# Products with the identity into an unused bank, at the beginning of stages and in the tiles of the narrow attentions

**Profiler page.** The page is one execution under the profiler, slowest core; times in us unless marked ns, Lnnn a source line. Parts: engine busy times, 40 slices in busy tenths (PEclk is TensorE's granted clock), DMA queues, the critical chain, the costliest instruction groups (busy, mean ns, idle before and its releaser), DMA issues. The chain is left out here.

```text
span 1320.5 us, 16894 instructions
## 1 busy us (share of the span) xinstructions
PE 1143.7 (87%) x6091; PEld 804.1 (61%) x6091; DVE 842.5 (64%) x1637; ACT 663.2 (50%) x1205; POOL 427.1 (32%) x422
## 2 busy tenths in 40 slices
PE   4999999679999999899675976958599997799997
PEld 3666666357777588678552543646488873388643
DVE  5665665448887457513678997437675537657767
ACT  2555556347777521270546874655265516621363
POOL 0677776665552000150511000433055524100000
PEclk9999999879999999799798998978799998899999
DMA  4233343161000125300205000010111102026201
GB/s 140 100 123 128 106 145 107 38 216 29 29 25 1 72 104 196 123 1 0 97 3 213 1 1 0 0 33 2 65 40 48 40 16 112 1 96 207 81 8 56
DMA packets 37984, 92.62 MB, mean 70 GB/s; under 512 B 3597, under 2 KB 18253, under 8 KB 32845
## 3 DMA queue, kind: packets, MB, share of 16 engines
q1 hardware_dynamic: 37902, 91.55, 20.0%
HBM read 83.14 MB, written 8.39 MB: 69 GB/s over the span
## 5 line engine op out<-in xcount | busy, mean ns | idle before, releaser
L589 POOL TENSOR_TENSOR roped<-roped,turned 128x512 f32<-128x512 f32 x96 | 126.8, 1341 | 87.8 <-DVE turned L553 83.2
L1139 POOL MEMSET BIG<- 128x4096 f32 x8 | 27.8, 3519 | 199.5 <-DVE HN L206 199.5
L789 ACT ACTIVATE probs<-PS,nmax 128x257 f32<-128x257 f32 x128 | 59.0, 474 | 28.1 <-DVE nmax L830 28.1
L537 DVE TENSOR_TENSOR qh_low<-PS,qh 128x512 fp32r<-128x512 f32 x32 | 22.1, 690 | 75.0 <-ACT qh L469 75.0
L738 PE MATMUL PS<-kT,BIG 128*128 128x257 f32 x256 | 64.6, 398 | 2.0 <-POOL kT L698 1.2
L553 DVE TENSOR_TENSOR roped<-PS,rope_q_sb 128x512 f32<-128x512 f32 x96 | 64.2, 679 | 3.1 <-PE PS L139 3.1
L137 PE MATMUL PS<-wa_HT,wa_wqk 128*128 128x512 f32 x160 | 63.2, 395 | 1.6 <-DVE wa_HT_low L252 1.6
L830 DVE TENSOR_REDUCE nmax<-PS 128x1 f32<-128x257 f32 x128 | 47.0, 412 | 25.9 <-PE PS L738 25.6
L138 PE MATMUL PS<-wa_HT_low,wa_wqk 128*128 128x512 f32 x160 | 63.0, 393 | 0.0
L139 PE MATMUL PS<-wa_HT,wa_wqk_low 128*128 128x512 f32 x160 | 62.8, 392 | 0.0
L285 PE MATMUL PS<-ident,HN 128*128 128x128 f32 x160 | 31.4, 342 | 36.0 <-DVE HN L206 17.1
(11 more groups left out here) (303 smaller groups left out, 3296.2 us busy)
## 6 DMA issues: line engine op xcount, KB each, us to landing
piece<-in_ffw SPq DMA_DIRECT2D x16, 1024.0 KB, 5.2
wo<-in_ffw SPq DMA_DIRECT2D x8, 1024.0 KB, 6.4
wa_wo<-in_ffw SPq DMA_DIRECT2D x8, 1024.0 KB, 5.3
f_w<-ternary SPq DMA_DIRECT2D x3, 2048.0 KB, 10.9
wa_raw<-in_wqk SPq DMA_DIRECT2D x20, 256.0 KB, 2.7
wq_raw<-in_wq SPq DMA_DIRECT2D x16, 256.0 KB, 5.3
kv<-in_ctx SPq DMA_DIRECT2D x32, 128.0 KB, 2.2
wo<-in_wo SPq DMA_DIRECT2D x1, 4096.0 KB, 16.8
```

The source lines that it names most:

```text
L589: return pool.tensor_tensor(kept, kept, turned[:, m, half(j)], ALU.add)
L789: act.activation(probs[:, b % 2, g, 0:L], PS[:, g, 0:L], ACT.Exp, bias=nmax[:, b % 2, g:g + 1], accum_out=rsum[:, b % 2, g:g + 1]).then_in ...
```

**Starting point.**

- median of 3 runs: 1323.18 us (1320.69 to 1326.67)
- profiled execution, its own time: 1322.24 us
- span of the profile: 1320.5 us
- TensorE matmul busy: 1143.7 us (87%)
- VectorE busy: 842.5 us (64%)
- ScalarE busy: 663.2 us (50%)
- GpSimd busy: 427.1 us (32%)
- mean granted TensorE clock: 0.945

**Computes.**

```python
x = x + _L0_xattn_ref(_layernorm(x), ctx_512, ...)  # 16 heads, rope, low-rank keys, 257 keys
x = x + _L0_attn_ref(_layernorm(x), ...)            # 16 heads of 32: narrow attention "sa"
x = x + _L0_ffn_ref(_layernorm(x), ...)             # 512 -> 2048 -> 512, quantised, with biases
x = x + _L1_xattn_ref(_layernorm(x), ctx_512, ...)  # 16 heads of 32: narrow attention "xa"
x = x + _L1_attn_ref(_layernorm(x), ...)            # 16 heads of 128, 4 key heads: wide attention
x = x + _L1_ffn_ref(_layernorm(x), ...)             # quantised, tanh gelu
return x
```

**Patch.** A helper, `keep_busy`, multiplies the identity by the identity (128 x 128, float32) a number of times into the first 128 columns of a bank that nothing else uses at that time; nobody reads the results. It is called where TensorE's program has a stage's first wait, behind the transposes of tiles 1 to 5 of four of the layer norms, and before the values of each tile in the two narrow attentions: 274 products in all. No other instruction changes.

```diff
+        def keep_busy(pe, bank, times):
+            for _ in range(times):
+                pe.matmul(PS[:, bank, 0:P], ident[:, :], ident[:, :], start=True, stop=True)
...
-        def ln_tensor(pe, use, banks, tiles=range(NT), split=None):
+        def ln_tensor(pe, use, banks, tiles=range(NT), split=None, spare=None):
...
                 last.then_inc(ln_turn, 1)
+                if spare is not None and t:
+                    keep_busy(pe, spare, 3)
...  # queries of the first cross attention
                     pe.wait_ge(ident_in, 16)
-                    ln_tensor(pe, 0, LN_BANKS, tiles=EARLY, split=0)
+                    keep_busy(pe, 2, 16)
+                    ln_tensor(pe, 0, LN_BANKS, tiles=EARLY, split=0, spare=2)
...
+                    keep_busy(pe, 1, 22)
                     reduce(H - 1)
                     absorb(H - 1)
...  # its contexts
+                    keep_busy(pe, 0, 26)
                     turn_ends()
...  # output projection (wv is None in that of the wide attention)
                     pe.wait_ge(w_in, 16 * loads)
+                    if wv is None:
+                        keep_busy(pe, 0, 10)
...  # projections of the narrow attentions
-                    def norm(t):
+                    def norm(t, spare=None):
...
-                        ln_tensor(pe, use, LN_RING, [t], split=split_norms.index(use))
+                        ln_tensor(pe, use, LN_RING, [t], split=split_norms.index(use), spare=spare)
...
                     for t in EARLY:
-                        norm(t)
+                        norm(t, PROJ_RING[0])
...  # narrow attentions
-                SCORE_RING, PV_RING, OUT_RING = (0, 1), (2, 3), (4, 5)
+                SCORE_RING, PV_RING, OUT_RING, SPARE_BANK = (0, 1), (2, 3), (4, 5), 7
...
-                    in_steps((3, score), (0, value), (-1, output))
+                    def wait_busy(t):
+                        keep_busy(pe, SPARE_BANK, 28 if t == 0 else 3)
+
+                    in_steps((3, score), (0, wait_busy), (0, value), (-1, output))
...  # projections of the wide attention
-                    ln_tensor(pe, use, LN_BANKS, tiles=EARLY, split=split_norms.index(use))
+                    ln_tensor(pe, use, LN_BANKS, tiles=EARLY, split=split_norms.index(use), spare=0)
...  # wide attention
                     def value(t):
+                        if t == 0:
+                            keep_busy(pe, out_bank(1, 3), 22)
                         pe.wait_ge(spread_done, t + 1)
...  # first feed forward
                     pe.wait_ge(parts_clear, 2)
+                    keep_busy(pe, 0, 20)
                     turn_x(0)
```

**Outcome.** The kernel now needs 0.62% less time.

The kernel with the change took 1314.45 us (median of 5 runs, 1313.99 to 1317.08) against 1323.18 us: the ratio is 0.9938, with a 95% interval of 0.9918 to 0.9958. That is 8.7 us, or 0.62%, against the 16 us that were forecast. The clock moved far more than the time. The first line is that of the core's clock, the others are the timeline of TensorE (start, us, instruction, idle time before it) at the places of the earlier trace rows.

A forecast was written before the change was run, and what follows sets the result against it. TensorE does most of the kernel, but waits where stages begin and then runs at half rate. Stage returns of 24 us less 8 us lost leave 16 us, 1323 to 1307 us, between 1296 and 1318.

The forecast's parts named there:

- the 16 us that were forecast: Whole kernel: 24 us returned by stage, less 8 us lost, leaves 16 us, 1323 to 1307.
- half rate behind gaps, and filler that holds the clock: Stage beginnings: first products after a wait run at half rate, about 145 of 1320.5 us in all; filler prevents it.
- the cost of a product and its fit: Gaps: about 0.24 us per 128-column product at full clock; 22 fit before the last reduction, 28 in the attention's 7.90 us.
- 4 us for each narrow attention: Two narrow attentions: products just after a gap are on the path, as other engines wait for them; 4 us each.
- the sum of 24 us: All stages together: time returned by products just after gaps, estimated from pairs at half and full rate.
- 3 us for the contexts and 2 us for the feed forward's begin: Contexts and feed forward's begin: products just after the gap are on the path, returning 3 and 2 us.
- 3 us for the wide attention's first values, 1.5 for the last reduction: Wide attention's first values and last reduction: products just after the gap are on the path, returning 3 and 1.5 us.
- Losses that were set too low: All stages: a third, 8 us, goes into waits for VectorE, ScalarE and GpSimd or into filler that runs late.
- the stated range: Whole kernel: forecast time between 1296 and 1318 us.
- The strongest way to the slower side: Some five gaps: clock falls before filler starts, 20 to 28 products overrun by 3 to 5 us; 1333 us; slower 0.06.

**Why the forecast was right in direction, and the gain half as large as forecast.**

**The main cause.** The change gains 8.7 us (1323.18 to 1314.45 us) because at some stage beginnings TensorE is itself the engine that the next work waits for, and its first products there now run at 2.4 instead of 1.2 GHz. These lie among six places: the kernel's start, the last reduction, the layer norms of the first narrow and of the wide attention, the wide attention's first values, and its output projection. With the filler in these six places alone the kernel took 1313.14 us against 1322.47 on the same chip; with the filler in all the other places alone it took 1321.96 us, a ratio of 0.9995 (0.9985 to 1.0004). The mean granted clock was 0.962 in the first and 0.965 in the second.

The table sets each part's forecast beside what it gained in the traces, in us. The lead of an instruction is how much earlier it starts than in the trace before, and a part gains what the lead rises by in it. The last column is the same in a kernel that has no filler in that part: for the six places the kernel with the filler in all the other places alone, for the rest the kernel with the filler in the six places alone.

| part | forecast | gained with the change | gained without filler there |
|---|---|---|---|
| start | 1.5 | 1.6 | -0.2 |
| last reduction | 1.5 | 0.4 | -0.7 |
| contexts | 3 | -0.6 | -0.7 |
| layer norms of the two narrow attentions | 2 | 2.1 and -1.3 | 1.4 and 0.0 |
| the two narrow attentions | 8 | 0.2 and -0.5 | 0.6 and 1.0 |
| first feed forward | 2 | 0.2 | -0.3 |
| layer norm of the wide attention | 1 | 1.4 | -0.7 |
| its first values | 3 | 1.2 | 0.8 |
| its output projection | 2 | 2.0 | 0.8 |

Each entry rests on one pair of traces, and leads wander by about 1 us where nothing changed. Against the last column the filler's share is clearest at the start (1.8 us) and in the wide attention's layer norm (2.1); in its first values it is 0.4 us and not shown to be any.

**Right: half rate behind gaps, and filler that holds the clock.** The forecast had the first products after a wait at half rate, and filler that prevents it. The plainest rows are those of the wide attention's output projection. The timeline of TensorE before and after, some products of the same group (start, us):

```profile
1149.83 0.63 PE L968 MATMUL PS<-wa_out_w,wa_out_part_low 128*128 128x512 f32 x1
1150.26 0.63 PE L966 MATMUL PS<-wa_out_w,wa_out_part 128*128 128x512 f32 x1
...
1152.39 0.44 PE L968 MATMUL PS<-wa_out_w,wa_out_part_low 128*128 128x512 f32 x1
```

```profile
1137.60 2.47 PE L136 MATMUL PS<-ident 128*128 128x128 f32 x20 [1.05 <-PEq L1664]
1142.08 0.47 PE L978 MATMUL PS<-wa_out_w,wa_out_part 128*128 128x512 f32 x1 [2.00 <-issue]
...
1143.29 0.39 PE L980 MATMUL PS<-wa_out_w,wa_out_part_low 128*128 128x512 f32 x1
1143.52 0.39 PE L978 MATMUL PS<-wa_out_w,wa_out_part 128*128 128x512 f32 x1
...
1144.65 0.39 PE L980 MATMUL PS<-wa_out_w,wa_out_part_low 128*128 128x512 f32 x1
```

Starts are 0.43 us apart before and 0.23 us after. Nothing waits between these products, so each of them advances the next: the product at 1149.83 leads by 6.5 us and the one at 1152.39 by 7.7, and the lead stays to the end of the kernel. The part was forecast at 2 us and gave 2.0, which is partly luck: with no filler there it still gained 0.8, as seven products ran at half rate in that execution and eleven before. The start (1.5 forecast, 1.6 measured), the layer norm of the first narrow attention (2.1) and that of the wide one (1 forecast, 1.4 measured) are of the same kind: projections that stream behind the transposes. The Trainium skill, page "TensorE: Matmul & The Clock Gate", section "What's actually happening", has it that "the default state is throttled, and activity releases the throttle"; the rows agree, 0.63 us behind an idle gap and 0.39 us behind filler.

**Right: the cost of a product and its fit.** The forecast estimated 0.24 us for one of the 128 column products at full rate, and that 28 of them fit into the narrow attention's gap of 7.90 us. They took 6.52 us, 0.233 each, and 1.85 us of the gap were left. The 16 at the kernel's start took 6.67 us, 0.42 each, nearly twice as long, inside a gap too.

**Wrong: 4 us for each narrow attention.** This is the step that failed, a third of the sum of 24 us. It took it that other engines wait for the values there. In fact the values wait for ScalarE, which spreads a tile's probabilities after GpSimd and VectorE have made them. The rows are ScalarE's timeline and TensorE's second tile, before and then after:

```profile
638.73 2.54 ACT L1411 ACTIVATE sa_probsT<-sa_turned 32x512 f32<-32x512 f32 x4 [2.40 <-DVE sa_turned L1437]
```

```profile
646.10 1.94 PE L1379 MATMUL PS<-sa_probsT,sa_v 128*32 128x128 f32 x32 [1.13 <-ACT sa_probsT L1411]
```

```profile
634.58 2.54 ACT L1426 ACTIVATE sa_probsT<-sa_turned 32x512 f32<-32x512 f32 x4 [2.45 <-DVE sa_turned L1452]
```

ScalarE's first spreading starts 4.15 us earlier after the change (638.73 less 634.58); the stage's first scores lead by 4.6. The values of the first tile lead by the same 4.15 us (641.33 to 637.18). The next scores, at full rate, lead by up to 5.7 us, but then TensorE waits 1.96 us for ScalarE instead of 1.13, and the second tile's values lead by 4.15 us again (646.10 to 641.95). What the clock gives back turns into a longer wait. Nor did the filler of the later tiles eat up a gain: from the first tile's values to the eighth's it is 41.13 us before, 41.14 with the change and 41.32 without these products. The two attentions moved the lead by 0.2 and -0.5 us. With their 98 products left out the kernel took 1314.23 us, the same as with them (1314.45).

**Wrong: 3 us for the contexts and 2 us for the feed forward's begin.** The forecast took the products behind these two gaps to be on the path as well. They gave -0.6 and 0.2 us. Their filler ended 2.7 to 2.8 us before the wait, and the clock fell again. That alone was not the reason: with filler that lasted to within 0.9 us of the end of these gaps and those of the narrow attentions, the first scores of the contexts took 1.97 instead of 3.77 us, the mean clock rose to 0.980, and the kernel took 1314.24 us. A later group of scores in the contexts still ran at half rate then (3.40 us), so that stage was not tested at full rate throughout, and which engine sets the pace in these two was not tested by itself: the cause stays open there.

**Too high: 3 us for the wide attention's first values, 1.5 for the last reduction.** In the wide attention, at full rate, the four products of the first tile took 3.70 us, before 6.73, and the lead rose from 4.5 to 7.6 us. From the second tile on TensorE waits for ScalarE again, 1.25 us where it waited for nothing before, and at the output projection 1.2 us of the 3 were left. Even these are not shown to be the filler's: with no filler there the first tile took 5.46 us and the part gained 0.8. The last reduction gave 0.4 us of 1.5. The wide attention's rows, before and after:

```profile
1098.58 6.73 PE L1728 MATMUL PS<-wa_probsT,wa_v 128*128 128x512 f32 x8 [6.30 <-ACT wa_probsT L1744]
...
1106.24 3.70 PE L1728 MATMUL PS<-wa_probsT,wa_v 128*128 128x512 f32 x8
```

```profile
1094.04 3.70 PE L1745 MATMUL PS<-wa_probsT,wa_v 128*128 128x512 f32 x8 [1.19 <-ACT wa_probsT L1761]
...
1100.00 3.70 PE L1745 MATMUL PS<-wa_probsT,wa_v 128*128 128x512 f32 x8 [1.25 <-ACT wa_probsT L1761]
```

**Losses that were set too low, and luck.** The forecast set 8 us aside, a third of its sum, for gains lost in waits and for filler that runs late, and gave no row for that third. The parts that gave nothing (contexts 3, narrow attentions 8, feed forward 2, second narrow layer norm about 1) were forecast at 14 us together and came to -2.0, so about twice what was set aside was lost; the six places were forecast at about 10 us and gave 8.7. That 1314.45 us still lies in the stated range is owed to this deduction and to the width of the range, not to the parts, more than half of whose sum came out at nothing.

**Filler that delays.** Of filler that runs late one case shows. In the layer norm of the second narrow attention TensorE has value products between the transposes and hardly a gap for its 15 filler products: the lead fell by 1.3 to 1.4 us in each of the four kernels that had them there, and by 0.04 us in the one that had not. The strongest way to the slower side, filler at half rate that overruns its gap by 3 to 5 us in some five places, did not come about: behind the start the groups of 10 to 28 products took 0.23 to 0.25 us a product. Its own terms add up to 15 to 25 us of overrun, which its 1333 us, 10 us above before, does not show.

**What the mean clock would have said.** The Trainium skill, page "TensorE: Matmul & The Clock Gate", section "Terms", prices time below full rate at that time x (1 - K/N), K/N being the granted share of the clock. An estimate by it: the time at half rate fell from 145 to 68 us, so the change would bring half of the difference, 38 us, and the filler of the other places alone, at a clock of 0.965 (92 us at half rate), 26 us. Measured were 8.7 and 0.5 us (1322.47 to 1321.96). The measurements decide: such a price is an upper bound here. In the trace before, TensorE was busy in only 96 of some 143 us at half rate, and in the narrow attentions faster products only lengthened its waits.

**What to carry to other kernels.**

Before time at a low clock is priced, follow the first instruction behind the gap to whoever waits for it: filler pays only where a stream of TensorE's products without waits comes next (here projections behind a layer norm, and an output projection), and there by the difference in spacing, 0.43 against 0.23 us, times the products that ran at half rate (seven or eleven behind the same gap, in two kernels without filler there). Where each tile waits for a softmax on other engines, the same clock turns into a longer wait, and filler between products that already follow each other costs time, 1.3 us for 15 products here. Pairing the same instruction in two traces shows per stage which of the two it is, where the mean clock does not; a single pair of traces is not sure to within 1 us, so a run without the filler of a place is needed to call its gain shown.

**What the runs showed of the hardware that was not expected.**

Time and mean granted clock came apart: 1313.14 us at 0.962, 1314.45 at 0.974, 1314.24 at 0.980, 1321.96 at 0.965. A stretch at half rate can also begin later instead of going away: in the first narrow attention the values of the first and of the second tile ran at half rate before (1.93 and 1.94 us), and with the filler only the second tile's did (1.62 us). How long it lasts behind the same gap is not fixed: the wide attention's first values took 6.73 us before and 5.46 in a kernel that had no filler there either. And at the very start the profile's clock reads 1.00 although products there take 0.63 us (before, at 24.07 us), so a reading of the first slices rests on durations.
